# Experts stage of a small language tower: normalisation, routing and ranks in one loop over 512 tokens, and rows scattered into a DRAM region per expert

## The chip, the cores and the metric

The kernel runs on one core of a Trainium2 chip. The metric is device time in microseconds (us) of one execution. Times of the kernel before are the median of three runs, and one further execution was profiled; every row below is from that one.

## The reference

16 sequences of 512 tokens, so 8,192 tokens of width D = 192, go through an embedding with two attention layers, a neighbourhood attention, a dense feed-forward, a second attention over sets of tokens, and at the end a mixture of experts. Only this last part is touched:

```
n = layernorm(h)                                   # no gamma or beta
x = layernorm(n) * gamma + beta                    # normalised a second time
probs = softmax(x @ router_w)                      # 8 experts
topw, topi = top_k(probs, 2); topw = topw / sum(topw)
y_e = silu(x @ w1[e]) @ w2[e]                      # 192 -> 768 -> 192
h = h + n + sum over the two chosen e of topw_e * y_e
```

The kernel computes only the two chosen experts of each token. It sorts the 16,384 pairs of token and expert into "slots", whole groups of 512 slots per expert, 40 groups in all, and multiplies each group by one expert's weights.

## The kernel before

The engines' programs are written by hand, each in its own order, and wait for each other on semaphores. Every stage is a block of its own: the next block's instructions start only when the last of this one has ended on all engines. P is 128, a tile is 128 tokens, a group 4 tiles (TT = 4), so there are 64 tiles and 16 groups; the running values H stay on the chip.

The experts' stage (`experts_stage`, L2248) is a row of five blocks:

- Three small loads (gamma, beta and the router's weights), L2272 to L2274.
- `turned_norm` (called with the name moe_norm): per group, statistics on DVE (L1028), the power -0.5 on POOL (L1076), the scaled rows on DVE (L1038) twice over, the sum into H (L1043), 8 transposes on PE (L1095), two copies with gamma and beta on ACT (L1111), and a store of the rows to `x_rows` in DRAM (L1122).
- `route`: products with the router for all 16 groups, then softmax, the two largest, ranks and running sums on all 64 tiles at once: DVE steps of 128x512 values (as L2711, L2712). They end in a slot number per pair (L2718). POOL then issues 128 indirect DMAs (L2742), each of which writes 128 row numbers of 4 bytes to `slot_rows`. SP reads the list back once all have landed (L2594), PE turns it, and DVE makes the lists `tokens` and `results` of it.
- `slot_products`: per group of 512 slots, POOL gathers rows of `x_rows` by `tokens` (4 indirect DMAs, L2347), PE turns them (L2390), multiplies by w1 (L2402) and w2 (L2413), ACT applies silu (L2439), DVE scales and copies (L2455, L2463), and POOL scatters the results to `y_rows` by `results` (4 indirect DMAs, L2359). SP loads each group's weights by the expert's number (L2318, L2321). All of it is double-buffered.
- `combine_experts`: reads the two results of each token from `y_rows` (L2495), adds them into H by the gates (L2519), and stores the output.

Of the kernel before, what the change touches and what calls it, by code (L numbers as in the profile page):

```python
# [2241 lines left out]
SLOTS = SLOT_GROUPS * GROUP_ROWS  # L2242


def experts_stage(nc, H, idn, gamma, beta, router_w, w1, w2, const, rows_out, out_stored):

    E, hidden = w1.shape[0], w1.shape[2]
    assert E == 8  # L2250
    x_rows = nc.dram_tensor("x_rows", (TOKENS, D), F32).ap()

    y_rows = nc.dram_tensor("y_rows", (2 * TOKENS + SLOTS, D), F32).ap()
    slot_rows = nc.dram_tensor("slot_rows", (SLOTS, 1), F32).ap()
    with ExitStack() as stage:
        st = Store(nc, stage, "experts")
        gamma_beta = st.sb("gamma_beta", [C2, 2, 2])
        gates = st.sb("gates", [P, 2, TILES])
        tokens = st.sb("tokens", [P, SLOTS // P], I32)
        results = st.sb("results", [P, SLOTS // P], I32)  # L2260
        group_expert = st.sb("group_expert", [P, SLOT_GROUPS], I32)
        with ExitStack() as part:
            pt = Store(nc, part, "moe")
            xT = pt.sb("xT", [C2, 2, TOKENS])
            router = pt.sb("router", [C2, 2, E])
            small_in = st.sem("small_in")
            with nc.Block() as block:

                @block.sync
                def _(sp):  # L2270
                    with nc.allow_non_contiguous_dma(reason="one value per partition"):
                        sp.dma_start(gamma_beta[:, :, 0], gamma.rearrange("(c p) -> p c", c=2)).then_inc(small_in, 16)  # L2272
                        sp.dma_start(gamma_beta[:, :, 1], beta.rearrange("(c p) -> p c", c=2)).then_inc(small_in, 16)
                    sp.dma_start(router[:, :, :], router_w.rearrange("(c p) e -> p c e", c=2)).then_inc(small_in, 16)  # L2274
                    sp.wait_ge(small_in, 48)
# [7 lines left out]
def slot_products(nc, idn, gamma_beta, w1, w2, hidden, tokens, results, group_expert, x_rows, y_rows):  # L2283
# [4 lines left out]
    with ExitStack() as part:  # L2288
# [3 lines left out]
        index = pt.sb("index", [P, 2, TT], I32)  # L2292
        index_out = pt.sb("index_out", [P, 2, TT], I32)
        x = pt.sb("x", [P, 2, TT, D])
# [8 lines left out]
        gathered = [pt.sem("gathered_even"), pt.sem("gathered_odd")]  # L2303
        stored = [pt.sem("stored_even"), pt.sem("stored_odd")]
        indexed, turned_done, turned_copied = pt.sem("indexed"), pt.sem("turned_done"), pt.sem("turned_copied")
# [4 lines left out]
        with nc.Block() as block:  # L2310

            @block.sync
            def _(sp):
                def expert(g):
                    return sp.value_load(group_expert[0:1, bass.ds(g, 1)], min_val=0, max_val=7)
# [7 lines left out]
                def turn(g, c):  # L2323
                    e = expert(g + 2)

                    sp.wait_ge(hid_done, g * M + M)
                    load_first(e, c)
                    sp.wait_ge(out_done, g + 1)
                    load_second(e, c)

                for c in range(2):
                    e = expert(c)
                    load_first(e, c)
                    load_second(e, c)
# [5 lines left out]
            def _(pool):  # L2340
                def gather(g, c):

                    pool.tensor_copy(index[:, c, :], tokens[:, bass.ds(g * TT, TT)]).then_inc(indexed, 1)
                    pool.wait_ge(indexed, g + 1)
                    pool.sem_inc(begun, 1)
                    for k in range(TT):
                        pool.indirect_dma_start(x[:, c, k, :], None, x_rows[:, :],  # L2347
                                                bass.IndirectOffsetOnAxis(ap=index[:, c, k:k + 1].bitcast(U32), axis=0)
                                                ).then_inc(gathered[c], 16)

                def scatter(g, c, pair):

                    pool.wait_ge(stored[c], pair * (16 * TT))
                    pool.tensor_copy(index_out[:, c, :], results[:, bass.ds(g * TT, TT)]).then_inc(out_indexed, 1)
# [3 lines left out]
                    for k in range(TT):  # L2358
                        pool.indirect_dma_start(y_rows[:, :], bass.IndirectOffsetOnAxis(ap=index_out[:, c, k:k + 1].bitcast(U32), axis=0),  # L2359
                                                y[:, c, k, :], None).then_inc(stored[c], 16)  # L2360

                def later_gather(g, c, pair):

                    pool.wait_ge(turned_done, g - 1)
                    pool.wait_ge(gathered[c], pair * (16 * TT))
                    gather(g, c)

                gather(0, 0)
                gather(1, 1)
                later_gather(2, 0, 1)  # L2370
                later_gather(3, 1, 1)
                with pool.Fori(2, PAIRS) as it:
                    for c in range(2):
                        later_gather(it * 2 + c, c, it)
                        scatter(it * 2 + (c - 4), c, it - 2)
                for pair in (PAIRS - 2, PAIRS - 1):
                    for c in range(2):
                        scatter(pair * 2 + c, c, pair)
# [4 lines left out]
            def _(pe):  # L2383
                def turn_x(g, c, pair):
                    pe.wait_ge(gathered[c], pair * (16 * TT) + 16 * TT)
# [144 lines left out]
def route(nc, xT, router, idn, routing, gates, tokens, results, group_expert, slot_rows, E):  # L2530

    NT = SLOTS // P
    MAXG = GROUPS
    with ExitStack() as part:
        pt = Store(nc, part, "route")
        logits_t = pt.sb("logits_t", [E, 2, SEQ])
        full = [P, TILES, E]
        probs = pt.sb("probs", full)  # L2540
        left = pt.sb("left", full)
        equal = pt.sb("equal", full)
        masks = [pt.sb("mask1", full), pt.sb("mask2", full)]
        both = pt.sb("both", full)
        count = pt.sb("count", full)
        sums = [pt.sb("sums_a", full), pt.sb("sums_b", full)]
        place = pt.sb("place", full)
        high = pt.sb("high", [P, TILES])
        top1 = pt.sb("top1", [P, TILES])
        index = pt.sb("index", [P, TILES])  # L2550
        known = pt.sb("known", [P, routing.shape[1]])
        sizes = pt.sb("sizes", [P, E, MAXG])
        ends = [pt.sb(f"ends{n}", [P, E]) for n in range(4)]
        base = pt.sb("base", [P, E])
        past = pt.sb("past", [P, SLOT_GROUPS, E])
        owner = pt.sb("owner", [P, SLOT_GROUPS])
        slots_f = pt.sb("slots_f", [P, TILES])
        slots = pt.sb("slots", [P, 2, TILES], I32)
        rows = pt.sb("rows", [P, 2, NT // 2])
        second = pt.sb("second", [P, 2, NT // 2])  # L2560
        filled = pt.sb("filled", [P, 2, NT // 2])
        listed = pt.sb("listed", [NT // 2, 2, P])
        product = pt.ps("product", [E, 2, SEQ])
        turned = pt.ps("turned", [P, 2, SEQ])
        ranks = pt.ps("ranks", [P, SEQ])
        totals = pt.ps("totals", [P, SEQ])


        at = 0
        views = []  # L2570
        for width in (2 * TILES, NT, E * MAXG, SLOT_GROUPS, TILES * E, P, P):
            views.append(known[:, at:at + width])
            at += width
        result_rows, empty_rows, firsts, group_numbers, number, before, ones = views
        number = number.rearrange("p (t e) -> p t e", e=E)
        product_done, copied, turned_done, placed, known_in = (
            pt.sem("product_done"), pt.sem("copied"), pt.sem("turned_done"), pt.sem("placed"), pt.sem("known_in"))
        turn_begun = pt.sem("turn_begun")
        own, exp_ready, exp_done = pt.sem("own"), pt.sem("exp_ready"), pt.sem("exp_done")
        masks_ready, ranked, slots_ready, list_in = pt.sem("masks_ready"), pt.sem("ranked"), pt.sem("slots_ready"), pt.sem("list_in")  # L2580
        scattered = pt.sem("scattered")

        def wide(x):
            return x[:, :].unsqueeze(2).to_broadcast(full)

        with nc.Block() as block:

            @block.sync
# [281 lines left out]
```

## Time and profile before

| | us |
|---|---|
| median of three runs | 5810.74 |
| lowest and highest of them | 5797.49, 5813.43 |
| profiled execution, span of the trace | 5798.7 |
| PE busy of that span | 4540.5 (78%) |
| DVE, ACT, POOL busy | 2801.0, 2289.7, 1440.8 |

The profiled execution has no other time of its own than its span, which is 12.0 us under the median. How to read the table: the busy shares are means over the whole program, and the changed stage is its last fifth; for it, the table of windows and the rows of the timeline below count, not the means.

### The profile page before, as it was taken

The numbers are of one execution on the slowest core, as the hardware profiler recorded it, in microseconds if no ns is written. First come the engines' busy times: TensorE is split into PE (matmuls) and PEld (weight loads), VectorE is DVE, ScalarE is ACT, GpSimd is POOL, SyncE is SP. The second block draws the span as 40 slices with busy tenths as digits, with TensorE's granted clock in tenths as the row PEclk, the third lists the DMA queues.
The fourth block names the chain that finished last, engine by engine and source line by source line (L and its number), as shares of the span: only waits on it lengthen the run. The fifth ranks groups of instructions, "written<-read, shape, count | busy, mean of one in ns | idle before, by whom it ended". The sixth has DMA issues, their size and how long they took to land. (4 is left out here: it accounts for less than half of the span.)

```text
span 5798.7 us, 82791 instructions
## 1 busy us (share of the span) xinstructions
PE 4540.5 (78%) x24812; PEld 2586.6 (45%) x24812; DVE 2801.0 (48%) x4899; ACT 2289.7 (39%) x3727; POOL 1440.8 (25%) x1427
## 2 busy tenths in 40 slices
PE   4679998967999981488858959999999330999993
PEld 2323333322333331236635647777777310676672
DVE  4978887497888741424441034444444630111113
ACT  2546666254666622126632224554554110111110
POOL 5710000072000000102220022332332236444441
PEclk8879999987999996559979979999999565999996
DMA  6632221063222205100010000000000000433445
GB/s 85 176 94 81 75 79 52 1 175 102 80 76 77 59 0 80 13 2 11 22 55 8 0 8 1 1 1 1 1 1 1 27 21 9 105 98 106 107 96 153
DMA packets 391117, 310.78 MB, mean 54 GB/s; under 512 B 58365, under 2 KB 376496, under 8 KB 390960
## 3 DMA queue, kind: packets, MB, share of 16 engines
q1 hardware_dynamic: 359984, 264.45, 16.9%
q0 software_dynamic: 22528, 37.85, 3.4%
q10 hardware_dynamic: 8448, 6.29, 0.3%
q8 instruction: 110, 1.80, 0.1%
q14 instruction: 47, 0.39, 0.0%
HBM read 201.71 MB, written 105.55 MB: 53 GB/s over the span
## 5 line engine op out<-in xcount | busy, mean ns | idle before, releaser
L781 DVE TENSOR_REDUCE att_neg_max<-att_s_ps 128x1 f32<-128x512 f32 x1536 | 995.7, 686 | 198.2 <-PE att_s_ps L595 191.1
L723 ACT ACTIVATE att_probs<-att_st_ps 128x1024 f32<-128x1024 f32 x768 | 750.0, 1016 | 407.5 <-PE att_st_ps L658 407.3
L595 PE MATMUL att_s_ps<-att_k_sb,att_q_sb 96*128 96x512 bf16 x1536 | 557.0, 395 | 96.9 <-DVE att_neg_max L781 61.4
L658 PE MATMUL att_st_ps<-att_q_sb,att_k_sb 99*128 99x512 bf16 x1536 | 461.1, 383 | 14.2 <-DMA att_q_sb<-att_max_rows 6.9
L2402 PE MATMUL slots_hid_ps<-slots_xT,slots_w 96*128 96x512 f32 x960 | 420.4, 594 | 0.0
L639 PE MATMUL att_o_ps<-att_probs,att_v_sb 128*32 128x512 f32 x3072 | 410.9, 607 | 1.4 <-ACT att_probs L723 1.4
L595 PEld LDWEIGHTS att_s_ps<-att_k_sb,att_q_sb 96*128 96x128 bf16 x1536 | 133.1, 97 | 609.6 <-DVE att_neg_max L781 506.1
L2168 POOL TENSOR_TENSOR sets_shifted<-sets_logits,sets_high 128x768 f32<-128x768 f32 x64 | 210.0, 3282 | 750.6 <-DVE sets_high L2223 750.6
L2439 ACT ACTIVATE slots_hid<-slots_hid_ps 128x512 f32<-128x512 f32 x240 | 143.3, 597 | 617.1 <-PE slots_hid_ps L2402 612.6
L756 POOL CAST att_max_parts<-att_neg_max 128x16 bf16<-128x16 f32 x96 | 19.0, 198 | 1216.9 <-DVE att_neg_max L781 1216.9
L2413 PE MATMUL slots_out_ps<-slots_w,slots_hid 128*128 128x192 f32 x1920 | 318.7, 326 | 1.3 <-DVE slots_y L2463 1.3
L2073 ACT ACTIVATE sets_outer_t<-sets_ring 128x512 f32<-128x512 f32 x384 | 222.4, 597 | 236.5 <-PE sets_ring L1962 236.5
L2413 PEld LDWEIGHTS slots_out_ps<-slots_w,slots_hid 128*128 128x128 f32 x1920 | 311.1, 190 | 2.0 <-issue 2.0
L2402 PEld LDWEIGHTS slots_hid_ps<-slots_xT,slots_w 96*128 96x128 f32 x960 | 182.1, 191 | 212.3 <-issue 212.3
L898 PE MATMUL dense_out_ps<-dense_staged,tok_wf 128*128 128x512 f32 x576 | 252.3, 601 | 16.0 <-ACT dense_staged L885 16.0
L2455 DVE TENSOR_SCALAR slots_xT<-slots_turned_ps,experts_gamma_beta 96x512 f32<-96x512 f32 x80 | 61.0, 802 | 416.0 <-PE slots_turned_ps L2390 416.0
L1962 PE MATMUL sets_ring<-main_idn,sets_outer 128*128 128x128 f32 x1536 | 235.1, 283 | 17.5 <-ACT sets_outer_t L2073 17.5
L458 PE MATMUL proj_v_ps<-tok_wv,proj_staged 128*128 128x384 f32 x256 | 126.9, 656 | 118.2 <-DVE proj_v_sb L492 118.2
L2359 POOL DMA_INDIRECT y_rows<-slots_y,slots_index_out x160 | 156.8, 980 | 205.7 <-DVE slots_y L2463 169.1
L1974 PE MATMUL sets_v_ps<-sets_outer_t,sets_wv 128*32 128x128 f32 x3072 | 203.6, 279 | 0.7 <-ACT sets_outer_t L2073 0.6
L1962 PEld LDWEIGHTS sets_ring<-main_idn,sets_outer 128*128 128x128 f32 x1536 | 168.4, 141 | 77.1 <-issue 38.3
L658 PEld LDWEIGHTS att_st_ps<-att_q_sb,att_k_sb 99*128 99x128 bf16 x1536 | 137.6, 98 | 122.9 <-ACT att_probs L723 33.1
(312 smaller groups left out, 7953.8 us busy)
## 6 DMA issues: line engine op xcount, KB each, us to landing
slots_w<-in_L_ffn_w_dram SPq DMA_DIRECT2D x80, 576.0 KB
att_q_sb<-q_parts SPq DMA_DIRECT2D x576, 64.0 KB, 2.2
att_k_sb<-k_parts SPq DMA_DIRECT2D x576, 64.0 KB, 2.2
v_rows<-proj_v_sb SPq DMA_DIRECT2D x96, 256.0 KB, 3.1
att_v_sb<-v_rows SPq DMA_DIRECT2D x96, 256.0 KB, 2.9
q_parts<-proj_parts_q SPq DMA_DIRECT2D x96, 192.0 KB, 2.3
k_parts<-proj_parts_k SPq DMA_DIRECT2D x96, 192.0 KB, 2.6
combine_y<-y_rows SPq DMA_DIRECT2D x32, 384.0 KB, 5.0
```

The lines of the kernel that those rows point to most:

```text
L595: pe.matmul(s_ps[:, m % 2, :], q_sb[0:96, s, h, P * q:P * q + P], k_sb[0:96, s, h, :], start=True, stop=True).then_inc(s_done, 1)
L639: last = pe.matmul(o_ps[PAD * h:PAD * h + PAD, :], v_sb[:, s, t, PAD * h:PAD * h + PAD], probs[:, t % 2, h, :], start=(t == 0), stop=(t == ...
L658: last = pe.matmul(st_ps[:, h, :], k_sb[0:ROWS, s, h, P * t:P * t + P], q_sb[0:ROWS, s, h, :], start=True, stop=True)
L723: act.activation(probs[:, t % 2, 2 * half:2 * half + 2, :], st_ps[:, 2 * half:2 * half + 2, :], ACT.Exp, scale=SCALE).then_inc(exp_done, 1)
L781: dve.tensor_reduce(neg_max[:, s % 2, h, q:q + 1], s_ps[:, m % 2, :], AX.X, ALU.max, negate=True).then_inc(s_read, 1)
L898: last = pe.matmul(out_ps[:, half, m, :], wf[:, g, P * m:P * m + P], staged[:, half, g, :], start=(g == 0), stop=(g == NG - 1))
L1962: last = pe.transpose(bank(OT[k])[:, P * m:P * m + P], outer[:, q % 2, 2 * k + m // 2, P * (m % 2):P * (m % 2) + P], idn[:, :])
L1974: last = pe.matmul(v_ps[j:j + PAD, g, :], wv[:, m, :], outer_t[:, q % 2, 2 * h + m, :], start=(m == 0), stop=(m == 1))
L2073: act.activation(dst, src, ACT.Copy).then_inc(ring_copied, counted(number))
L2168: pool.tensor_tensor(shifted[:, :, :], logits[:, :, :], high[:, :].unsqueeze(2).to_broadcast([P, NH, SETS]), ALU.subtract).then_inc(shifte ...
L2402: last = pe.matmul(hid_ps[:, at, :], w1_sb[:, c, k, P * m:P * m + P], xT[:, c, k, :], start=(k == 0), stop=(k == 1))
L2413: last = pe.matmul(out_ps[:, k // 2, D * (k % 2):D * (k % 2) + D], hid[:, c, m, P * k:P * k + P], w2_sb[:, c, m, :], start=(m == 0), stop= ...
```

## The change

Blocks one to three become one block, `dispatch`, written out for all 16 groups. Per group g it normalises twice, turns, scores, chooses two experts, and ranks the pairs within their expert by a running count (`seen`) that is carried from group to group. Since each expert now has a region of its own in DRAM (`x_slots`, 8,704 rows for each of 8 experts), a slot number is the region's start plus the running rank, known as soon as the group is ranked. POOL scatters the rows themselves, 784 bytes each: 192 values, the number of the result row in column 192, and padding. There are 8 indirect DMAs of 128 rows per group.

The second normalisation is done on ACT: POOL works out the second factor from the first (the variance of a normalised row follows from its own), 5 small operations, and ACT writes each row twice (once per chosen expert) with that factor. The tiles `rows` have two buffers, `half = g % 2`.

SP fills what the scatter leaves empty: 8 spare groups at the start, and one group of 512 rows behind each expert's last row, at an address read from the counts. `slot_products` no longer gathers: SP loads each group's 512 rows as one contiguous DMA from a base that it reads from a table, and POOL takes the result rows' numbers from column 192. The blocks' products, their order on PE, ACT and DVE, the scatter to `y_rows`, and `combine_experts` stay.

```diff
-            turned_norm(nc, "moe_norm", H, idn, xT, twice=True, gamma_beta=gamma_beta, store_to=x_rows)
-            route(nc, xT, router, idn, const["routing"], gates, tokens, results, group_expert, slot_rows, E)
-        slot_products(nc, idn, gamma_beta, w1, w2, hidden, tokens, results, group_expert, x_rows, y_rows)
+        dispatch(nc, H, idn, gamma, beta, router_w, const["routing"], gamma_beta, gates, group_expert, group_base, x_slots)
+        slot_products(nc, idn, gamma_beta, w1, w2, hidden, group_expert, group_base, x_slots, y_rows)
...
+        rows = pt.sb("rows", [P, 2, 2, TT, WIDE])
...
+            @block.sync
+                sp.wait_ge(fill_set, 1)
+                for j in range(SPARE):
...
+                sp.wait_ge(table_set, 1)
+                for e in range(E):
+                    count = sp.value_load(counts_i[0:1, e:e + 1], min_val=0, max_val=TOKENS)
+                    sp.dma_start(x_slots[bass.ds(count + e * CAP, GROUP_ROWS), :].rearrange("(p k) w -> p k w", k=TT),
+                                 fill[:, e, :, :]).then_inc(filled, 16)
...
+            @block.gpsimd
+                pool.memset(power[:, :], -0.5).then_inc(power_set, 1)
+                pool.memset(rows[:, :, :, :, :].rearrange("p a n k w -> p (a n k w)"), 0.0).then_inc(zeroed, 1)
+                pool.memset(fill[:, :, :, :].rearrange("p f k w -> p (f k w)"), 0.0).then_inc(zeroed, 1)
+                def powers(g):
+                    pool.wait_ge(var_done, g + 1)
...
+                    pool.tensor_tensor(rstd[:, half, :], var[:, half, :], power[:, :], ALU.pow).then_inc(rstd_done, 1)
...
+                    pool.tensor_tensor(rstd2[:, half, :], square[:, :], power[:, :], ALU.pow).then_inc(pool_steps, 1)
+                def scatter(g):
+                    pool.wait_ge(slots_ready, g + 1)
+                    pool.wait_ge(rows_done, (g + 1) * 2 * TT)
+                    pool.wait_ge(numbered, (g + 1) * 2)
+                    for n in range(2):
+                        for k in range(TT):
+                            pool.indirect_dma_start(x_slots[:, :], bass.IndirectOffsetOnAxis(ap=slots[:, half, n, k:k + 1].bitcast(U32), axis=0),
+                                                    rows[:, half, n, k, :], None).then_inc(scattered[half], 16)
+                powers(0)
+                powers(1)
+                for g in range(GROUPS):
+                    scatter(g)
+                    if g + 2 < GROUPS:
+                        powers(g + 2)
...
+            @block.tensor
+                for g in range(GROUPS):
+                    if g + 1 < GROUPS:
+                        turn(g + 1)
+                        score(g + 1)
+                    rank(g)
...
+            @block.scalar
+                def scale_rows(g):
+                    act.wait_ge(once_done, (g + 1) * TT)
+                    act.wait_ge(pool_steps, (g + 1) * 4)
+                    if g >= 2:
+                        act.wait_ge(scattered[half], 16 * 2 * TT * (g // 2))
...
+                            act.activation(rows[:, half, n, k, 0:D], once[:, half, k, :], ACT.Copy, scale=rstd2[:, half, k:k + 1]).then_inc(rows_done, 1)
+                for g in range(GROUPS):
+                    if g + 1 < GROUPS:
+                        scale_rows(g + 1)
+                        copy_turned(g + 1)
+                    exponentials(g)
...
+            @block.vector
+                for g in range(GROUPS):
+                    shift(g)
+                    if g + 2 < GROUPS:
+                        statistics(g + 2)
+                    if g + 1 < GROUPS:
+                        normalise(g + 1)
+                    choose(g)
+                    slot_numbers(g)
...
 def slot_products
+                def load_rows(base, c):
+                    sp.dma_start(x[:, c, :, :], x_slots[bass.ds(base, GROUP_ROWS), :].rearrange("(p k) w -> p k w", k=TT)).then_inc(x_in[c], 16)
...
                 def turn(g, c):
-                    e = expert(g + 2)
+                    e, base = expert(g + 2), base_of(g + 2)
+                    sp.wait_ge(turned_done, g + 1)
+                    sp.wait_ge(out_indexed, g + 1)
+                    load_rows(base, c)
                     sp.wait_ge(hid_done, g * M + M)
                     load_first(e, c)
                     sp.wait_ge(out_done, g + 1)
                     load_second(e, c)
```

`powers(g)` has three multiplications and additions between its two powers, each waiting for the one before. `choose(g)` waits for the exponentials and is 20 small DVE steps of at most 128x32 values up to the masks that `rank(g)` (two matmuls on PE) waits for; `slot_numbers(g)` waits for the ranks and is 6 such steps up to the slot numbers that `scatter(g)` waits for.

On POOL, the experts' stage up to the products: the powers of the old norm, then the 128 scatters of row numbers stood in a row (the piece with the minus signs shows its end), and now the rows with the plus signs, of which the last six repeat per group (disp_rows are the tiles that ACT writes, x_slots the regions in DRAM):

```order
-L1076 TENSOR_TENSOR moe_norm_rstd<-moe_norm_var,moe_norm_power 128x4
-L1017 UNCONDITIONAL_BRANCH
-L2735 UNCONDITIONAL_BRANCH
-L2742 DMA slot_rows<-route_known,route_slots 20480x1 x128
-L2586 UNCONDITIONAL_BRANCH
...
+L2394 DMA x_slots<-disp_rows,disp_slots 73728x196 x8
+L2376 TENSOR_TENSOR disp_rstd<-disp_var,disp_power 128x4
+L2378 TENSOR_TENSOR disp_square<-disp_mean_var,disp_rstd 128x4
+L2380 TENSOR_TENSOR disp_square<-disp_square,disp_rstd 128x4
+L2382 TENSOR_SCALAR disp_square<-disp_square 128x4
+L2384 TENSOR_TENSOR disp_rstd<-disp_square,disp_power 128x4
```

The 128 DMAs in one row are now 16 bursts of 8, and behind each burst g stand the powers of group g + 2.

On ACT, the logits' copies and the one exponential over all tokens of `route` (minus), and the start of `dispatch` (plus; groups 0, then 1, then 2 are scaled and copied):

```order
-L2644 ACTIVATE route_logits_t<-route_product 8x512
-L2639 REGISTER_ALU
-L2639 COMPARE_AND_BRANCH
-L2646 ACTIVATE route_equal<-route_left 128x512
...
+L2465 ACTIVATE disp_rows<-disp_once,disp_rstd 128x192 x8
+L2473 ACTIVATE disp_xT<-disp_turned,experts_gamma_beta 96x512 x2
+L2465 ACTIVATE disp_rows<-disp_once,disp_rstd 128x192 x8
+L2473 ACTIVATE disp_xT<-disp_turned,experts_gamma_beta 96x512 x2
+L2478 ACTIVATE disp_exps<-disp_left 128x32
+L2465 ACTIVATE disp_rows<-disp_once,disp_rstd 128x192 x8
+L2473 ACTIVATE disp_xT<-disp_turned,experts_gamma_beta 96x512 x2
+L2478 ACTIVATE disp_exps<-disp_left 128x32
```

The exponential of group g now stands behind the scaled rows and the copies of group g + 1.

## Rows read from the trace of the kernel before

**Rows 1.** Windows: from:to length, busy us (count) per engine, PEclk, DMA share, GB/s.

```profile
4554.00:4670.00 116.00, 30.99 (x128) 23.16 (x128) 103.03 (x432) 22.93 (x32) 33.51 (x33) 0.50 0.16 55
4670.00:4737.00 67.00, 41.25 (x132) 11.07 (x132) 26.38 (x67) 10.14 (x18) 0.00 (x0) 0.78 0.04 11
4737.00:4917.00 180.00, 0.00 (x0) 0.00 (x0) 2.32 (x6) 0.00 (x0) 123.10 (x128) 0.50 0.02 0
4917.00:4940.00 23.00, 4.53 (x19) 3.73 (x20) 3.15 (x9) 1.28 (x1) 10.33 (x14) 0.50 0.56 145
4940.00:5700.00 760.00, 758.73 (x3181) 525.12 (x3180) 99.25 (x156) 143.30 (x240) 312.30 (x383) 1.00 0.38 99
```

**Rows 2.** Timeline, the stage's first instant and its first product with w1.

```profile
4553.49 0.36 DVE L2231 TENSOR_TENSOR main_H<-sets_out_ps,main_H 128x192 f32<-128x192 f32 x1 [2.94 <-PE sets_out_ps L2021]
...
4939.65 22.73 PE L2402 MATMUL slots_hid_ps<-slots_xT,slots_w 96*128 96x512 f32 x48
```

**Rows 3.** Timeline, `route`'s scatters on POOL and what stands around them.

```profile
4736.35 0.20 DVE L2718 CAST route_slots<-route_slots_f 128x64 int32<-128x64 f32 x1
4737.44 1.10 POOL L2742 DMA_INDIRECT slot_rows<-route_known,route_slots  x1 [72.26 <-DVE route_slots L2718]
...
4891.67 0.96 POOL L2742 DMA_INDIRECT slot_rows<-route_known,route_slots  x1 [11.41 <-issue]
...
4909.38 0.96 POOL L2742 DMA_INDIRECT slot_rows<-route_known,route_slots  x1 [0.30 <-issue]
4917.24 0.32 SPq L2594 DMA_DIRECT2D route_listed<-slot_rows  x1
```

**Rows 4.** One line, L1859: min/median/max ns, first and last start.

```profile
L1859 POOL MEMSET sets_qk<- x1: 5224/5224/5224, 3399.9 to 3399.9; 128x6144 f32 x1
```

**Rows 5.** POOL's powers (groups), and a small POOL step (timeline).

```profile
L1076 POOL TENSOR_TENSOR moe_norm_rstd<-moe_norm_var,moe_norm_power 128x4 f32<-128x4 f32 x32 | 33.4, 1044 | 74.5 <-DVE moe_norm_var L1035 74.5
...
331.66 0.20 POOL L761 CAST att_max_parts<-att_max_rest 128x16 bf16<-128x16 f32 x1 [0.17 <-POOL att_max_rest L758]
```

**Rows 6.** Timeline, one group of the old norm.

```profile
4571.26 1.94 PE L1095 MATMUL moe_norm_turned<-main_idn,moe_norm_rows 128*96 128x128 f32 x8 [17.81 <-DVE moe_norm_rows L1038]
...
4571.61 1.14 DVE L1028 BATCH_NORM_STATS2 moe_norm_stats<-main_H 128x6 f32 x4
...
4572.67 1.23 DVE L1038 TENSOR_SCALAR moe_norm_once<-main_H,moe_norm_mean_var,moe_norm_rstd 128x192 f32 x4
4573.33 1.44 ACT L1111 ACTIVATE moe_xT<-moe_norm_turned,experts_gamma_beta 96x512 f32 x2 [21.58 <-PE moe_norm_turned L1095]
```

**Rows 7.** ACT at two widths (groups), and scaled copies from SBUF (timeline).

```profile
L2082 ACT ACTIVATE sets_v<-sets_logits_ps 128x192 f32<-128x192 f32 x64 | 20.8, 324 | 0.0
L2073 ACT ACTIVATE sets_outer_t<-sets_ring 128x512 f32<-128x512 f32 x384 | 222.4, 597 | 236.5 <-PE sets_ring L1962 236.5
...
120.04 4.34 ACT L410 ACTIVATE proj_staged<-tok_hT,tok_norm 128x512 f32<-128x512 f32 x6 [0.61 <-PEq L444]
```

**Rows 8.** Timeline, two small DVE steps, the second waiting for the first.

```profile
4732.32 0.17 DVE L2708 TENSOR_TENSOR route_base<-route_ends 128x8 f32<-128x8 f32 x1
4732.52 0.17 DVE L2709 TENSOR_SCALAR route_base<-route_base 128x8 f32<-128x8 f32 x1
```

**Rows 9.** Timeline, start of the products, and one group's products with w1.

```profile
4922.60 0.19 POOL L2343 COPY slots_index<-experts_tokens 128x4 int32<-128x4 int32 x1 [12.26 <-POOLq L2586]
...
4934.29 1.94 PE L2390 MATMUL slots_turned_ps<-main_idn,slots_x 128*96 128x128 f32 x8 [13.65 <-DMA slots_x<-x_rows,slots_index]
...
5027.83 10.47 PE L2402 MATMUL slots_hid_ps<-slots_xT,slots_w 96*128 96x512 f32 x24
```

**Rows 10.** Last result scatter, a window behind it, and the next block's first DMA.

```profile
5706.49 0.96 POOL L2359 DMA_INDIRECT y_rows<-slots_y,slots_index_out  x1 [0.30 <-issue]
...
5709.00:5710.00 1.00, 0.00 (x0) 0.00 (x0) 0.00 (x0) 0.00 (x0) 0.00 (x0) 0.50 0.00 0
...
5718.51 1.50 SPq L2495 DMA_DIRECT2D combine_y<-y_rows  x3
```

More of the change, by code:

```diff
@@ L2241 @@
 SLOT_GROUPS = 2 * TOKENS // GROUP_ROWS + 8
-SLOTS = SLOT_GROUPS * GROUP_ROWS
+EXPERTS = 8
+CAP = TOKENS + GROUP_ROWS
+DUMP = EXPERTS * CAP
+WIDE = D + 4
+SPARE = 8
+FILLS = EXPERTS + SPARE
+Y_ROWS = 2 * TOKENS + FILLS * GROUP_ROWS
 def experts_stage(nc, H, idn, gamma, beta, router_w, w1, w2, const, rows_out, out_stored):
     E, hidden = w1.shape[0], w1.shape[2]
[L2250 to L2254, printed above, removed]
+    assert E == EXPERTS
+    x_slots = nc.dram_tensor("x_slots", (DUMP + SPARE * GROUP_ROWS, WIDE), F32).ap()
+    y_rows = nc.dram_tensor("y_rows", (Y_ROWS, D), F32).ap()
     with ExitStack() as stage:
@@ L2258, in experts_stage @@
         gates = st.sb("gates", [P, 2, TILES])
-        tokens = st.sb("tokens", [P, SLOTS // P], I32)
-        results = st.sb("results", [P, SLOTS // P], I32)
         group_expert = st.sb("group_expert", [P, SLOT_GROUPS], I32)
[L2262 to L2275, printed above, removed]
-            turned_norm(nc, "moe_norm", H, idn, xT, twice=True, gamma_beta=gamma_beta, store_to=x_rows)
-            route(nc, xT, router, idn, const["routing"], gates, tokens, results, group_expert, slot_rows, E)
@@ L2279, in experts_stage @@
-        slot_products(nc, idn, gamma_beta, w1, w2, hidden, tokens, results, group_expert, x_rows, y_rows)
-        combine_experts(nc, H, gates, y_rows, rows_out, out_stored)
-def slot_products(nc, idn, gamma_beta, w1, w2, hidden, tokens, results, group_expert, x_rows, y_rows):
+        group_base = st.sb("group_base", [P, SLOT_GROUPS], I32)
+        dispatch(nc, H, idn, gamma, beta, router_w, const["routing"], gamma_beta, gates, group_expert, group_base, x_slots)
+        slot_products(nc, idn, gamma_beta, w1, w2, hidden, group_expert, group_base, x_slots, y_rows)
@@ L2286, in slot_products @@
+def slot_products(nc, idn, gamma_beta, w1, w2, hidden, group_expert, group_base, x_slots, y_rows):
     M = hidden // P
@@ L2332, in _ @@
                     e = expert(c)
+                    load_rows(base_of(c), c)
                     load_first(e, c)
@@ L2340, in _, with numbers, scatter @@
             def _(pool):
-                def gather(g, c):
-                    pool.tensor_copy(index[:, c, :], tokens[:, bass.ds(g * TT, TT)]).then_inc(indexed, 1)
-                    pool.wait_ge(indexed, g + 1)
+                def numbers(g, c, slot, pair):
+                    pool.wait_ge(x_in[c], pair * 16 + 16)
                     pool.sem_inc(begun, 1)
[L2346 to L2354, printed above, removed]
+                    pool.tensor_copy(index_out[:, slot, :], x[:, c, :, D]).then_inc(out_indexed, 1)
+                def scatter(g, c, slot):
                     pool.wait_ge(out_indexed, g + 1)
@@ L2358, in scatter, with four @@
                     for k in range(TT):
-                        pool.indirect_dma_start(y_rows[:, :], bass.IndirectOffsetOnAxis(ap=index_out[:, c, k:k + 1].bitcast(U32), axis=0),
+                        pool.indirect_dma_start(y_rows[:, :], bass.IndirectOffsetOnAxis(ap=index_out[:, slot, k:k + 1].bitcast(U32), axis=0),
                                                 y[:, c, k, :], None).then_inc(stored[c], 16)
[L2362 to L2378, printed above, removed]
+                numbers(0, 0, 0, 0)
+                numbers(1, 1, 1, 0)
+                def four(first, last):
+                    for j in range(4):
+                        c = j % 2
+                        if not (last and j >= 2):
+                            pair = first // 2 + j // 2 + 1 if isinstance(first, int) else it * 2 + (j // 2 + 1)
+                            if not (isinstance(first, int) and first + j < 2):
+                                pool.wait_ge(stored[c], pair * (16 * TT) - 16 * TT)
+                            numbers(first + (j + 2), c, (j + 2) % 4, pair)
+                        scatter(first + j, c, j)
+                four(0, False)
+                with pool.Fori(1, SLOT_GROUPS // 4 - 1) as it:
+                    four(it * 4, False)
+                four(SLOT_GROUPS - 4, True)
                 for c in range(2):
@@ L2781, in constants @@
         r[:, None] + P * np.arange(2 * TILES)[None, :],
-        2 * TOKENS + np.arange(SLOTS).reshape(P, SLOTS // P),
-        alike(np.tile(np.arange(GROUPS) * GROUP_ROWS, 8)),
+        2 * TOKENS + np.concatenate([GROUP_ROWS * f + np.arange(GROUP_ROWS).reshape(P, TT) for f in range(FILLS)], axis=1),
+        alike(np.tile(np.arange(GROUPS) * GROUP_ROWS, EXPERTS)),
         alike(np.arange(SLOT_GROUPS)),
-        alike(np.tile(np.arange(8), TILES)),
+        alike(np.tile(np.arange(EXPERTS), TT)),
+        alike(np.tile(np.arange(EXPERTS) * CAP, TT)),
         r[:, None] < r[None, :],
```

443 lines of the change are left out of this document (252 added, 191 removed).

## The prediction

> **What bounds the kernel now.** I read three views: the windows, to see which stretch is limited by what; the timeline at the seams, for waits and landings; and groups and single rows for the price of one operation.
>
> The windows [rows 1] cut the experts' stage in two. From 4940 to 5700 PE is busy 758.73 of 760 us at full clock: the 40 groups of products are PE's, 19.0 us each, and what feeds them costs nothing while it comes in time. Ahead of them PE has little to do. DVE bounds the norm (103.03 of 116 us), routing takes 67 us, and for 180 us POOL alone works: 128 scatters, 123.10 us busy, everything else idle. The stage begins at 4553.85 (4553.49 + 0.36) and the first product with w1 runs at 4939.65 [rows 2]: 385.8 us lie ahead of the products, and the change is won or lost there. The question is what the time of one group in the new loop is, and which engine or chain of waits sets it.
>
> **The loop's period.** The programs hold a ring that goes once round per group. ACT's exponential of group g stands behind its scaled rows of group g + 1; these write the half of `rows` that scatter g − 1 reads, so they wait until that scatter has landed, and also for POOL's powers of g + 1, which stand on POOL behind scatter g − 1. Scatter g needs the slot numbers of g, which come out of the exponential of g. So scatter g cannot begin before scatter g − 1 has landed and everything below has run, and POOL idles meanwhile. Behind POOL's wait for slot numbers stand the powers that ACT and DVE need next; behind ACT's wait stand the turned copy and the exponential that DVE's choice needs. One turn of the ring:
>
> - *POOL's burst.* One scatter is 0.96 us and 0.30 us of idle follow [rows 3], so 7 × 1.26 + 1.1 = 9.9 us for 8. The rows are 784 bytes and not 4; the product stage's scatters of 768 bytes cost the same 0.96 [rows 10], so I take no extra.
> - *Powers.* Two at 1.04, three small ones at 0.20 [rows 5], four waits for itself of 0 to 0.17 us (same group), taken as 0.1: 3.1 us. The scatter's landing is covered by this if it takes less. Between 5709 and 5710, 1.55 us after the last result scatter's issue ended (5707.45), no byte moves any more [rows 10], so I take it as covered; the other bound is in the rivals. DVE's first normalisation (1.23 us [rows 6], after the first power) is covered too.
> - *ACT, PE, ACT.* A scaled copy of 512 columns from SBUF takes 4.34/6 = 0.72; two widths give 320 columns as 0.597 − 0.324 = 0.27 [rows 7]; so 0.45 for a row of 192, 3.6 for eight. PE's turn may start after the fourth (1.8) and takes 1.94 [rows 6]: 3.74. The copies 1.44 (same group): 5.2. The exponential of 32 columns is 0.2. With hops 5.7 us. Bounds per row: 0.324 and 0.72.
> - *DVE, PE, DVE.* Small dependent steps follow each other every 0.20 us [rows 8]; wider ones I give 0.215. 20 steps to the masks: 4.3. Two matmuls of ranks: not in the trace in this shape; two of the eight parts of a 1.94 us turn are 0.5, the whole turn 1.94; with waits I take 1.0. Six steps more, 1.3, and 0.4 for hops. From the slot numbers' end to POOL's first scatter 4737.44 − 4736.55 = 0.9 [rows 3]. Together 7.9 us. DVE's gates and row numbers lie beside PE's ranks; PE's scores of the next group (3.9, below) lie beside the choice.
>
> 9.9 + 3.1 + 0.1 + 5.7 + 0.1 + 7.9 = **26.8 us** per group.
>
> **The sum.** In order: block entry 0.5, 4554.4. POOL's memsets cover 3,136 + 12,544 columns; 6,144 took 5.224 us [rows 4], so 13.3 us, and ACT waits for the first and POOL's own powers for both: 4567.7. Powers of group 0, 3.1: 4570.8. Its rows, turn and copies, 5.4: 4576.2. Its scores, 8 products that each load a new weight block; I take twice a turn, 3.9: 4580.1. DVE then does two small steps (0.45), the statistics of group 2 (1.14 [rows 6] and 0.5 for aggregates), the first normalisation of group 1 (1.23): 4583.4. Then ring parts: 5.8 and 8.0, so scatter 0 begins at 4597.2. Fourteen turns, 14 × 26.8 = 375.2: scatter 14 at 4972.4. Scatter 15 waits for no landing, since there is no group 16 ahead of its exponential, so two bursts back to back, 20.3: 4992.7. The block's end: the last landing, SP's eight counted fills (3.2 MB, begun when the last ranks are known, some 20 us earlier), POOL's own end. The nearest row is the products' end, where the next block's first DMA was issued 11.1 us after the last scatter [rows 10]; the lower bound is 1.55 (same group). I take 9, nearer to the former since the same engine ends its block with the same kind of DMA: 5001.7.
>
> The products' start. Before, POOL's first copy was at 4922.60 and the first product 17.0 us later, PE's turn having waited for the gather until 4934.29 [rows 9]. Now the first rows come by one plain DMA ahead of the weights, but the second group's come behind 1.18 MB of weights. I take 13, with 8 and 17 as bounds: 5014.7, **75 us later** than 4939.65.
>
> In the products a gather leaves POOL and a load joins SP. The rows of g + 3 are issued behind w2 of g + 2, when the second products of g are done, and PE needs them after the w1 products of g + 2, 10.47 us later [rows 9]. 401 KB behind 590 KB at the 145 GB/s of the start [rows 1] is 6.8 us: hidden, 3.7 us to spare. If that cover goes, PE stalls 38 times. The last block is unchanged.
>
> So the profiled execution's 5798.7 becomes 5873.7, and the median, which is 12.0 above that execution, 5810.74 + 75 = **5886 us**. The break-even period is (4939.65 − 13 − 9 − 20.3 − 4597.2)/14 = 21.4 us.
>
> **The rivals.**
>
> *B, late landing.* The reading of the list began at 4917.24, when all row numbers had landed, 6.9 us after the last scatter's issue ended (4909.38 + 0.96) [rows 3]. If a burst here lands as late, the landing replaces the powers' 3.1 in the ring: 30.6 us, 14 × 3.8 = 53 us more, **5939**. For it: it is the only row with a wait for such a landing. Against: 128 scatters in a row of 4-byte writes precede it, and the bytes of [rows 10] are over at 1.55. The Trainium skill, "DMA: Bandwidth & Descriptors", section "Anatomy of one DMA — SWDGE (gpsimd) path", gives a DMA from GpSimd a fixed 2.0 us, mostly completion, plus its bytes by 436 GB/s. By that 100 KB would land in an estimated 2.2 us, the ring would stay at 26.8, and the 6.9 of the list, which disagrees, would belong to its own case. Chance 0.13.
>
> *C, the loop overlaps.* If scatters overlapped with the next group's work, as double buffers suggest, POOL alone would set the period: 9.9 + 3.1 + 0.9 = 13.9. Then scatter 14 begins at 4791.8, and the products 180.6 us earlier than in my sum, **5705, faster**. It decides below 21.4 us: the exponential of g would have to run before the landing of scatter g − 1. For it: POOL's own work is no more. Against: the order of ACT's rows is fixed in the program. Only if my reading of that order is wrong, or several terms are too large together, does it come. Chance 0.06.
>
> *D, the loads come late in the products.* If the two transfers move at the 99 GB/s that the products' window shows on average [rows 1], they take 10.0 us, and with two address reads and issue the rows come about 2 us late: 38 × 2 = 76, **5962**. Against: that mean is demand and not capacity. Chance 0.08.
>
> That the change overlaps less than its loops look is the forecast itself; that its products' part does nothing for PE is in the sum.
>
> **How the numbers follow.** The forecast has 0.73. Its own range: the period from 24.5 (rows at 0.324, no waits between powers, ranks 0.5, steps 0.20) is −32; rows at 0.72 are +30; the block's end −7 to +2, the products' start −5 to +4. Below that is 5842; to the other side B reaches 5945 with the two last terms, and one stall of POOL as at 4891.67 (11.41 of idle [rows 3]) makes it 5955. Range 5840 to 5955. It leaves out C, D and some tails. A measurement of this kernel can tell about 0.3%, 17 us, from no change: faster 0.06 (C), within it 0.03 (periods from 20.2 to 22.6, a tail of the forecast), slower 0.91.
>
> **What would show it.** Right: bursts of 8 scatters on POOL with some 17 us between, in which POOL works 3 us on powers; starts of bursts 26.8 us apart; ACT idle ahead of its first scaled row until the powers are done (or until a landing: B). DVE idle ahead of the sum of exponentials, released by ACT. Products' window still 760 us. Wrong: bursts 14 us apart (C), PE idle ahead of its turn in the products (D), or scaled rows, ranks or small steps far from 0.45, 1.0 and 0.215.

## The result, and the profile after

The change makes the kernel slower: 5836.44 us median of six runs against 5804.91 of six runs of the kernel before. The ratio on record is 1.0075, 95% interval 1.0061 to 1.0089, so 35 to 52 us; the two medians by themselves lie 31.5 us apart, a little under that interval. The forecast was slower, by 75 us, 5886 in a range of 5840 to 5955. 1.0075 is 43.5 us, which makes 5854 of the forecast's 5810.74; the plain median lies 3.6 us under the range's lower end. The sign and the mechanism held; the size was forecast too large.

In the trace the stage is followed from the last instruction of the stage ahead of it. In the profiled execution of the change that instruction ended at 4537.36, 16.5 us earlier than before [rows 2], in code that is the same in both. (In the traces of the seven kernels of the experiments it ended between 4543.9 and 4551.1; why this one was so early is not shown.) So spans are not compared below, only times from that instruction on. The timeline of the change, at the seams and for one turn of the loop:

```profile
4537.00 0.36 DVE L2231 TENSOR_TENSOR main_H<-sets_out_ps,main_H 128x192 f32<-128x192 f32 x1 [2.94 <-PE sets_out_ps L2021]
...
4579.03 1.13 POOL L2394 DMA_INDIRECT x_slots<-disp_rows,disp_slots  x1 [21.70 <-DVE disp_slots L2576]
...
4605.01 1.10 POOL L2394 DMA_INDIRECT x_slots<-disp_rows,disp_slots  x1 [12.75 <-DVE disp_slots L2576]
...
4614.00 0.96 POOL L2394 DMA_INDIRECT x_slots<-disp_rows,disp_slots  x1 [0.30 <-issue]
4614.98 1.05 POOL L2376 TENSOR_TENSOR disp_rstd<-disp_var,disp_power 128x4 f32<-128x4 f32 x1
...
4616.07 1.25 DVE L2515 TENSOR_SCALAR disp_once<-main_H,disp_mean_var,disp_rstd 128x192 f32<-128x192 f32 x4 [9.85 <-POOL disp_rstd L2376]
...
4617.15 1.06 POOL L2384 TENSOR_TENSOR disp_rstd<-disp_square,disp_power 128x4 f32<-128x4 f32 x1
...
4618.29 2.87 ACT L2465 ACTIVATE disp_rows<-disp_once,disp_rstd 128x192 f32<-128x192 f32 x8 [20.86 <-POOL disp_rstd L2384]
...
4619.83 1.95 PE L2416 MATMUL disp_turned<-main_idn,disp_rows 128*96 128x128 f32 x8 [16.93 <-ACT disp_rows L2465]
4621.82 1.44 ACT L2473 ACTIVATE disp_xT<-disp_turned,experts_gamma_beta 96x512 f32<-96x512 f32 x2 [0.65 <-PE disp_turned L2416]
4623.16 0.22 ACT L2478 ACTIVATE disp_exps<-disp_left 128x32 f32<-128x32 f32 x1
...
4630.96 1.10 POOL L2394 DMA_INDIRECT x_slots<-disp_rows,disp_slots  x1 [12.75 <-DVE disp_slots L2576]
...
4942.61 1.10 POOL L2394 DMA_INDIRECT x_slots<-disp_rows,disp_slots  x1 [12.75 <-DVE disp_slots L2576]
4945.81 0.96 POOL L2394 DMA_INDIRECT x_slots<-disp_rows,disp_slots  x1 [2.10 <-issue]
...
4963.60 0.96 POOL L2394 DMA_INDIRECT x_slots<-disp_rows,disp_slots  x1 [0.30 <-issue]
...
4968.29 0.37 SPq L2654 DMA_DIRECT2D slots_x<-x_slots  x1
...
4978.69 22.23 PE L2740 MATMUL slots_hid_ps<-slots_xT,slots_w 96*128 96x512 f32 x48
...
5744.99 0.96 POOL L2696 DMA_INDIRECT y_rows<-slots_y,slots_index_out  x1 [0.30 <-issue]
...
5751.77 18.32 SPq L2833 DMA_DIRECT2D combine_y<-y_rows  x9
```

The ring of the prediction is there to be read: burst (4605.01 to 4614.96), powers behind it, ACT's rows released by the second power, turn, copies, exponential, and 7.6 us later the next burst, released by DVE's slot numbers. POOL waits 12.75 us in nearly every turn, 13.03 in the longest. Scatter 0 to scatter 14 is 363.6 us, 26.0 per turn. The stage takes 441.3 us up to the first product with w1, against 385.8 before [rows 2]: 55.5 more. From there to the last result scatter it is 766.3, against 766.8 [rows 2, 10]: PE bounds the products as before, busy 759.31 of these 766.30 us, and the direct loads of rows cost it nothing. What comes behind the last scatter is 4.8 us shorter than before. 55.5 − 0.5 − 4.8 = 50.2, inside the interval of the ratio.

The window of the products (columns as in [rows 1]):

```profile
4978.69:5744.99 766.30, 759.31 (x3185) 525.65 (x3184) 100.37 (x158) 143.31 (x240) 160.54 (x197) 1.00 0.35 99
```

How long ACT waited for what, over the whole loop (the view of one line; idle us, times):

```profile
L2465 ACT ACTIVATE disp_rows<-disp_once,disp_rstd x128: 437/439/455, 4554.4 to 4932.4; 128x192 f32<-128x192 f32 x128
its engine sat idle before it (us, times) until:
  POOL disp_rstd L2384: 311.5, 15
  DVE disp_once L2515: 6.9, 1
```

The releaser is POOL's power 15 times of 16, never the DMA: the landing is covered, as forecast. The terms that the sum had wrong are taken up after the experiments.

### The profile page after: what moved, and what is told of

It reads as the page before. It is cut to its first block and busy times, and to the rows that moved or that the text cites. A ratio compares the mean times of both kernels' runs of the same rounds, so it can differ in the third digit from the quotient of the medians.

```text
span 5832.4 us, 83102 instructions
## 1 busy us (share of the span) xinstructions
PE 4566.8 (78%) x25000; PEld 2639.8 (45%) x25000; DVE 2832.4 (49%) x5177; ACT 2327.7 (40%) x3854; POOL 1304.7 (22%) x1277
## 5 line engine op out<-in xcount | busy, mean ns | idle before, releaser
L2416 PE MATMUL disp_turned<-main_idn,disp_rows 128*96 128x128 f32 x128 | 31.1, 424 | 261.4 <-ACT disp_rows L2465 261.4
```

## The experiments

The theory is the ring: scatter g waits for scatter g − 1 through POOL's powers and ACT's order. Its rivals are the number of buffers, the landing, and POOL's own work as the bound. Each kernel is the change with the edit shown; in the last three the edits add up. All compute the same.

**Four buffers alone.** `rows`, `slots` and the semaphores get four buffers.

```diff
-        rows = pt.sb("rows", [P, 2, 2, TT, WIDE])
+        rows = pt.sb("rows", [P, 4, 2, TT, WIDE])
...
-                        act.wait_ge(scattered[half], 16 * 2 * TT * (g // 2))
+                        act.wait_ge(scattered[g % 4], 16 * 2 * TT * (g // 4))
```

> Only the number of buffers of rows and slots goes from two to four. Ring theory: the scaled rows of g + 1 are held by POOL's powers, which stand behind scatter g - 1, and not by its landing (in the trace of the change ACT's wait of 20.9 us ends with POOL's second power), so bursts stay 25.95 us apart and the time stays within 0.3% of the change. Rival, the buffers: if two buffers were what serialises, bursts would come some 16 us apart and the time would fall by 14 x 10 = 140 us.

Measured: ratio to the kernel before 1.0095 (1.0066 to 1.0124), which overlaps the change's. The first and last burst with a predecessor in flight:

```profile
4589.41 1.13 POOL L2394 DMA_INDIRECT x_slots<-disp_rows,disp_slots  x1 [21.70 <-DVE disp_slots L2576]
...
4952.52 1.10 POOL L2394 DMA_INDIRECT x_slots<-disp_rows,disp_slots  x1 [12.73 <-DVE disp_slots L2576]
```

363.1 us for 14 turns, 25.94 each, with the same 12.7 us of waiting. The stage up to the first product is 2.3 us longer than in the change, since POOL clears twice as much of `rows` at its start. More buffers alone buy nothing: as long as the powers stand behind the burst, the ring does not run through the buffers.

**POOL's order alone.** The powers of g + 2 ahead of scatter g.

```diff
                 for g in range(GROUPS):
-                    scatter(g)
                     if g + 2 < GROUPS:
                         powers(g + 2)
+                    scatter(g)
```

> Only POOL's order changes: the powers of g + 2 ahead of scatter g. Ring theory: the powers (3.3 us from the burst's end to the scaled rows) leave the ring, and the landing L of the last scatter takes their place: period 25.95 - 3.3 + L. With L of 2.0 to 2.2 us, 24.7, so 14 x 1.2 = 17 us less than the change; with L of 6.9 as for the list of row numbers, 29.5, so 50 us more. Rival, POOL alone: nothing changes, since POOL does the same work.

Measured: ratio 1.0073 (1.0050 to 1.0097). That interval cannot tell 17 us from the change, but the trace can: 12 turns from 4610.37 to 4907.78 are 24.78 us each, and the stage up to the first product takes 423.8 us, 17.5 less. Now the landing releases ACT:

```profile
4662.00 1.58 POOL L2394 DMA_INDIRECT x_slots<-disp_rows,disp_slots  x1 [0.30 <-issue]
...
4668.95 0.96 POOL L2394 DMA_INDIRECT x_slots<-disp_rows,disp_slots  x1 [0.30 <-issue]
4669.93 1.05 POOL L2376 TENSOR_TENSOR disp_rstd<-disp_var,disp_power 128x4 f32<-128x4 f32 x1
...
4671.47 2.87 ACT L2465 ACTIVATE disp_rows<-disp_once,disp_rstd 128x192 f32<-128x192 f32 x8 [19.70 <-DMA x_slots<-disp_rows,disp_slots]
```

4671.47 − 4669.91 = 1.56 us from the end of the last issue to the landing: rival B's 6.9 us was the list of 4-byte rows and nothing of this scatter. By 1.56 the period would be 24.2; the other 0.6 is the 1.58 us issue in the first row of the fence, which comes back below. That 24.78 is so near the 24.7 expected is therefore luck: the landing was shorter than taken, and the long issue was not foreseen. In the burst at 4635.15 no issue is long, and the turn that it begins takes 24.18 us:

```profile
4635.15 1.10 POOL L2394 DMA_INDIRECT x_slots<-disp_rows,disp_slots  x1 [11.16 <-DVE disp_slots L2576]
...
4659.33 1.10 POOL L2394 DMA_INDIRECT x_slots<-disp_rows,disp_slots  x1 [11.18 <-DVE disp_slots L2576]
```

**ACT's order alone.** The exponential of g ahead of the rows of g + 1.

```diff
+                    exponentials(g)
                     if g + 1 < GROUPS:
                         scale_rows(g + 1)
                         copy_turned(g + 1)
-                    exponentials(g)
```

> Only ACT's order changes: the exponential of g ahead of the scaled rows of g + 1. Ring theory: two more waits tie scatter g to scatter g - 1 then: DVE's choice of g stands behind the normalisation of g + 1 (which waits for a power), and PE's ranks of g stand behind its scores of g + 1. By the latter: burst 9.9, powers 3.3, four scaled rows 1.5, turn 1.9, copies 1.5, scores 3.6, ranks 1.1, slot numbers 1.3, first scatter 1.05: 25.2 us, some 10 us less in all, within 0.3%. Rival, ACT's order alone is the ring: the choice would begin at once, bursts come 14 to 21 us apart, and the time falls by 70 us or more.

Measured: ratio 1.0058 (1.0040 to 1.0076), and bursts at 4586.44 and, 14 turns on, 4934.80, so 24.88 us per turn against 25.2 expected; the stage is 15.4 us shorter up to the first product (426.0). PE and DVE in one turn of it:

```profile
4679.43 3.58 PE L2426 MATMUL disp_logits<-disp_router,disp_xT 96*128 96x8 f32 x16 [1.53 <-ACT disp_xT L2473]
4682.86 0.61 PE L2436 MATMUL disp_ranks<-disp_both,disp_known 128*128 128x32 f32 x2
4683.29 0.61 PE L2437 MATMUL disp_ranks<-disp_seen,disp_known 128*128 128x32 f32 x2
4683.94 0.19 DVE L2570 TENSOR_TENSOR disp_place<-disp_ranks,disp_known 128x32 f32<-128x32 f32 x1 [4.59 <-PE disp_ranks L2437]
```

The ranks follow the scores without idle time, and DVE, long done with its choice, waits 4.59 us for them. ACT's order, which the prediction named as what ties the ring, is one of several ties of like length; without it the wait moves to PE's ranks behind the scores.

**Four buffers and POOL's order.** Both edits above.

> Four buffers and POOL's order together, ACT's order as in the change. Ring theory: no wait is left from scatter g - 1 to the choice of g; the period is then DVE's and ACT's own chain, from one set of slot numbers to the next: shift 0.45, statistics 1.7, normalisation 1.25, rows, turn, copies and exponential 5.2, choice, ranks and slot numbers 6.7: 15.4 us; 14 x 10.5 = 148 us less than the change, some 100 us less than the kernel before. Rival: another wait holds (DVE, PE), and the period stays over 20 us.

Measured: 5692.78 us against 5794.10, ratio 0.9825 (0.9805 to 0.9845): 101 us faster than the kernel before. Thirteen turns:

```profile
4591.82 1.13 POOL L2394 DMA_INDIRECT x_slots<-disp_rows,disp_slots  x1 [9.97 <-DVE disp_slots L2576]
...
4788.36 1.10 POOL L2394 DMA_INDIRECT x_slots<-disp_rows,disp_slots  x1 [1.53 <-DVE disp_slots L2576]
```

15.1 us each, POOL's wait 1.5 instead of 12.75. Two edits that are worth 0 and 17 us alone are worth some 150 together (289.5 us up to the first product), because each opens one of two ties around the same wait: the powers behind the burst, and the landing.

**ACT's order too**, then **PE's order too** (ranks of g ahead of the scores of g + 1).

```diff
                     if g + 1 < GROUPS:
                         turn(g + 1)
+                    rank(g)
+                    if g + 1 < GROUPS:
                         score(g + 1)
-                    rank(g)
```

> The kernel with four buffers and POOL's order, and besides ACT's order. With the ring gone the longest chain per group should be DVE's work up to the scaled rows of g + 1 (3.4 us), turn, copies and scores behind them (8.7), PE's ranks of g behind the scores (1.1) and the slot numbers (1.3): 14.5 us, against 15.1 measured without ACT's order; 14 x 0.6 = 8 us less than that kernel. Rival, ACT's order is what counts once the buffers are there: period at POOL's own 13.3 us, 25 us less.

> The same, and PE ranks group g ahead of its scores of g + 1. Then the slot numbers of g no longer wait for scores, and POOL's own work is the bound: 8 scatters 9.97 and powers 3.3, 13.3 us per group, bursts and powers without idle between them; 14 x 1.8 = 25 us less than four buffers and POOL's order alone. Rival: DVE's scores wait (shift of g + 1 behind the scores at 13.4 us) or the slot numbers keep it above 14.

Measured: ratios 0.9799 (0.9777 to 0.9821) and 0.9787 (0.9767 to 0.9807), so the step between them is not resolved by the ratios. In the traces, 13 turns each:

```profile
4587.56 1.13 POOL L2394 DMA_INDIRECT x_slots<-disp_rows,disp_slots  x1 [8.99 <-DVE disp_slots L2576]
...
4632.23 1.58 POOL L2394 DMA_INDIRECT x_slots<-disp_rows,disp_slots  x1 [0.30 <-issue]
...
4770.20 1.10 POOL L2394 DMA_INDIRECT x_slots<-disp_rows,disp_slots  x1 [0.43 <-POOL disp_rstd L2384]
```

```profile
4584.62 1.13 POOL L2394 DMA_INDIRECT x_slots<-disp_rows,disp_slots  x1 [5.73 <-DVE disp_slots L2577]
...
4758.12 1.10 POOL L2394 DMA_INDIRECT x_slots<-disp_rows,disp_slots  x1 [0.29 <-POOL disp_rstd L2384]
```

14.05 us with ACT's order (the first fence), where 14.5 were expected and the rival said 13.3. POOL is all but the bound here already: its own work is not 13.3 us but some 13.9, since nearly every burst holds one issue of 1.58 us instead of 0.96, and ahead of a burst it idles 0.43 us where the next kernel has 0.29. 13.35 us with PE's order as well (the second): POOL's own burst and powers, nothing else. Had the long issue stayed, the edit could have brought no more than the 0.14 of idle; the other 0.6 came because DVE's work moved too and the issue is long in hardly any burst any more (last section). So the 13.3 expected came out, in part by luck. The stage up to the first product: 274.8 and 260.4 us.

**A shorter start.** The last kernel, and besides: POOL clears a quarter of `fill` and of `rows` only the columns behind the 192 values, ACT copies the rest of `fill`, DVE's statistics no longer wait for the table. (One of ACT's copies stands ahead of its first rows and is not shown.)

```diff
-                pool.memset(rows[:, :, :, :, :].rearrange("p a n k w -> p (a n k w)"), 0.0).then_inc(zeroed, 1)
+                pool.memset(rows[:, :, :, :, D:WIDE].rearrange("p a n k w -> p (a n k) w"), 0.0).then_inc(zeroed, 1)
-                pool.memset(fill[:, :, :, :].rearrange("p f k w -> p (f k w)"), 0.0).then_inc(zeroed, 1)
+                pool.memset(fill[:, 0:4, :, :].rearrange("p f k w -> p (f k w)"), 0.0).then_inc(zeroed, 1)
...
                 copy_turned(0)
+                for f in (8, 12):
+                    act.activation(fill[:, f:f + 4, :, :], fill[:, 0:4, :, :], ACT.Copy).then_inc(zeroed, 1)
```

> The same, and a shorter start: POOL clears 3,136 + 128 columns instead of 6,272 + 12,544, ACT copies the rest in its idle time, and DVE's first statistics no longer wait for the table of constants. In the trace of the change one DVE addition of 128x4 values took 8.81 us beside POOL's memset; that should be 0.17 here. The first scatter should begin 31 us after the stage's start and not 44.0 (four buffers and POOL's order): 13 us less than with all orders, and about 2.4% less than the kernel before. Rival: the start is held by the loads of the router's weights or by ACT's copies, and gains under 5 us.

Measured: 5652.92 us against 5789.17, ratio 0.9764 (0.9746 to 0.9782), 2.4% faster than the kernel before, and 11 us under the last kernel's median. The first scatter begins 27.1 us after the stage's start (4551.12 to 4578.25). With all orders it was 39.85 (4544.77 to 4584.62, above), so the edit gains 12.7 of the 13 expected; the 31 was counted from the 44.0 of four buffers and POOL's order, and the orders had already taken 4 of that. The two starts, that of the kernel with all orders first:

```profile
4544.41 0.36 DVE L2231 TENSOR_TENSOR main_H<-sets_out_ps,main_H 128x192 f32<-128x192 f32 x1 [2.93 <-PE sets_out_ps L2021]
```

```profile
4550.76 0.36 DVE L2231 TENSOR_TENSOR main_H<-sets_out_ps,main_H 128x192 f32<-128x192 f32 x1 [2.93 <-PE sets_out_ps L2021]
...
4578.25 1.13 POOL L2394 DMA_INDIRECT x_slots<-disp_rows,disp_slots  x1 [5.72 <-DVE disp_slots L2581]
```

This kernel beats both the one before and the change. One part was missed: the addition took up to 1.29 us and not 0.17 (below).

## Why the prediction was right, and where its size failed

The terms, from the trace:

| | predicted us | measured us |
|---|---|---|
| stage's start to first scatter | 43.4 | 41.7 |
| burst of 8 | 9.9 | 9.95 |
| powers to ACT's first row | 3.1 + 0.1 | 3.33 |
| rows, turn, copies, exponential | 5.7 | 5.1 |
| choice, ranks, slot numbers, first issue, hops | 7.9 + 0.1 | 7.6 |
| one turn | 26.8 | 26.0 |
| fourteen turns | 375.2 | 363.6 |
| two last bursts | 20.3 | 21.95 |
| their end to the first product | 22 | 14.1 |
| stage up to the first product | 460.9 | 441.3 |

- *What bounds it, and the ring:* right. Bursts of 8 with POOL idle between, ACT released by the second power, DVE by ACT, and a products' window that did not change. The experiments show it: none of the three edits tried alone opens the ring, two together do, and the period falls to 15.1 us. Four buffers with ACT's or PE's order alone were not tried.
- *The period:* 0.8 us too long, 11.6 over the loop, in two terms. Eight scaled rows took 2.87 us, 0.36 for each (one alone takes 0.44, so they overlap), and not 0.45, so the turn began 1.54 us after the first row and not 1.8; with hops of nearly nothing that stretch was 0.6 shorter. Choice, ranks and slot numbers were 0.3 to 0.4 shorter, the powers 0.1 longer.
- *The two last bursts:* 1.7 us longer, by one issue that waited 2.10 us instead of 0.30 (4945.81). It is the 114th scatter of its block, as the one with 11.41 us in front of it [rows 3] was the 114th of its own; why is not shown.
- *The end of the block:* with 7.9 us the largest error outside the loop. I took 9 us for the block's end, by the end of the products [rows 10], and 13 for the products' start. The next block's first DMA came 3.73 us after the last issue's end (4968.29 − 4964.56), the first product 10.4 after that. The row I took it from belongs to another block; its own number changed too (5751.77 − 5745.95 = 5.8, where it was 11.1). Nor is the stretch a fixed price: in the kernels of the experiments it took 3.7 to 6.0 us. Why the products' end is now shorter was not tried: in the changed kernels POOL's program in the products holds no gathers, but no run separates this.
- *Costs taken as nothing:* the tail of the stage is 4.8 us shorter, the end just named, which the sum left as it was.
- *Rivals:* B is refuted by the landing of 1.56 us; why the list of 4-byte rows took 6.9 stays open. The Trainium skill, "DMA: Bandwidth & Descriptors", section "Anatomy of one DMA — SWDGE (gpsimd) path", whose fixed 2.0 us stood against the 6.9, is near what the trace of POOL's order alone shows, 0.96 of issue and 1.56, together 2.5 us. D did not come: the products took the same 766 us. C's break-even, a period under 21.4, was not met by the change, but was by the kernels without the ring, and they came out faster. Its other condition, that the exponential of g runs before scatter g − 1 has landed, was not enough: ACT's order alone meets it, and its period is 24.88. Its price of 5705 (a period of 13.9) is near the kernel with ACT's order: 14.05 us and a ratio of 0.9799, which is 5694 on the 5810.74 of the forecast.

So the change as a whole, one loop that scatters rows straight to their places, does pay, 1.7 to 2.4% against the kernel before, once the buffers and the order of the engines' programs let it overlap; in the order of the change it is a loss of 0.75%. What the loop and the scatter are each worth is not separated.

## What to carry to other kernels

Before counting on a double buffer, write down for each engine what stands behind each wait, and close the circle: here a stage of g + 1 stood ahead of one of g on ACT, PE and DVE alike, on POOL the powers of g + 1 stood behind a scatter, and more buffers alone bought nothing. Opening one tie of such a ring moves the wait to the next and shows almost nothing; judge an edit by its period in the trace, and try the edits together. A block's fixed ends (clearing, filling, draining) are to be priced from rows of blocks that end on the same work, and with both bounds kept.

## What was not expected of the hardware

POOL and DVE hold each other up. In the change, DVE's addition to 128x4 variances ran beside POOL's clearing of `fill`, and ended when that ended:

```profile
4540.32 10.55 POOL L2366 MEMSET disp_fill<- 128x12544 f32 x1
4540.51 1.14 DVE L2501 BATCH_NORM_STATS2 disp_stats<-main_H 128x6 f32<-128x192 f32 x4 [3.15 <-DMA disp_known<-in_routing_dram]
4541.68 0.38 DVE L2504 BATCH_NORM_AGGREGATE disp_mean_var<-disp_stats 128x2 f32<-128x6 f32 x4
4542.09 8.81 DVE L2506 TENSOR_SCALAR disp_var<-disp_mean_var 128x4 f32<-128x4 f32 x1
```

The statistics beside it took their usual time, the addition 8.81 us where 0.17 is its median. In the kernel with four buffers the statistics of the next group ran beside the clearing in 1.13 us, and the addition behind them took 9.75, up to the clearing's end again:

```profile
4550.18 1.13 DVE L2501 BATCH_NORM_STATS2 disp_stats<-main_H 128x6 f32<-128x192 f32 x4
...
4551.75 9.75 DVE L2506 TENSOR_SCALAR disp_var<-disp_mean_var 128x4 f32<-128x4 f32 x1
```

With the short clearing of the last kernel it was at most 1.29 and ended again with the clearing:

```profile
4551.58 2.72 POOL L2366 MEMSET disp_fill<- 128x3136 f32 x1
...
4553.02 1.29 DVE L2511 TENSOR_SCALAR disp_var<-disp_mean_var 128x4 f32<-128x4 f32 x1
```

The other way round, with powers ahead of the scatter, one DMA issue in a burst takes 1.58 us instead of 0.96, the one that begins beside DVE's addition of 128x768 values:

```profile
4661.79 0.96 DVE L2519 TENSOR_TENSOR main_H<-main_H,disp_once 128x768 f32<-128x768 f32 x1
```

It began 0.21 us ahead of that issue (4662.00, above), and the issue is 0.62 us longer, where 0.75 us of the addition were still to run (4661.79 + 0.96 − 4662.00). In the same kernel's burst at 4635.15 the issue began first, by 0.07 us, and neither was longer; in a later one the issue began 0.68 us into the addition, with 0.28 to run, and lost 0.15:

```profile
4637.82 0.96 POOL L2394 DMA_INDIRECT x_slots<-disp_rows,disp_slots  x1 [0.30 <-issue]
4637.89 0.96 DVE L2519 TENSOR_TENSOR main_H<-main_H,disp_once 128x768 f32<-128x768 f32 x1
...
4908.51 0.96 DVE L2519 TENSOR_TENSOR main_H<-main_H,disp_once 128x768 f32<-128x768 f32 x1
4909.19 1.11 POOL L2394 DMA_INDIRECT x_slots<-disp_rows,disp_slots  x1 [0.30 <-issue]
```

The five kernels with the powers ahead of the scatter agree: an issue that began inside the addition lost what was left of it less 0.13 us (0.62 of 0.75, 0.30 of 0.43, 0.22 of 0.35, 0.15 of 0.28), and one that began before it lost at most 0.11. That is why the long issue goes with PE's order: there the addition begins 0.12 us behind an issue in nearly every burst.

The Trainium skill, "SBUF — State Buffer", section "Who interferes with whom", has a DVE instruction with two SBUF inputs hold up GpSimd instructions that read SBUF, but says that a `tensor_tensor` was not seen to stall DMAs. The trace agrees with the first and not with the second: the addition has two inputs in SBUF, and the issue that began inside it lost 0.62 us. That the ports which the page names are the cause is not shown.

A burst's length does not depend on the bytes of its rows: 0.96 us of issue and 0.30 of idle per 128 rows, at 4 bytes [rows 3] and at 784 in the change.
